# Edge sorting beside the network: work between sweeps moved into them, in-group ranks by sums of signs

**Trace summary.** The page is one execution under the profiler, slowest core; times in us unless marked ns, Lnnn a source line. Parts: engine busy times, 40 slices in busy tenths (PEclk is TensorE's granted clock), DMA queues, the critical chain, the costliest instruction groups (busy, mean ns, idle before and its releaser), DMA issues. The chain is left out here.

```text
span 5253.9 us, 72046 instructions
## 1 busy us (share of the span) xinstructions
PE 4369.0 (83%) x14426; PEld 2244.0 (43%) x14426; DVE 3922.5 (75%) x8552; ACT 3121.6 (59%) x6420; POOL 3171.7 (60%) x2996
## 2 busy tenths in 40 slices
PE   3999979999995999958888688884999995776665
PEld 1444434444442444424443344432555553444443
DVE  4888858888886988957777899994777773555554
ACT  2777746666663666637777455552777773444443
POOL 3766645555552766643332566653777776777776
PEclk9999989999997999979999899997999997767766
DMA  3777854455543766647886677744655552222221
GB/s 75 167 162 167 169 114 101 99 103 103 102 93 82 156 152 150 140 93 190 205 206 153 153 174 176 170 105 104 162 160 157 157 158 77 53 55 54 55 54 42
DMA packets 1548381, 663.39 MB, mean 126 GB/s; under 512 B 1276482, under 2 KB 1367633, under 8 KB 1547950
## 3 DMA queue, kind: packets, MB, share of 16 engines
q1 hardware_dynamic: 1454302, 524.51, 44.0%
q0 software_dynamic: 93824, 136.24, 10.6%
HBM read 430.83 MB, written 235.44 MB: 127 GB/s over the span
## 5 line engine op out<-in xcount | busy, mean ns | idle before, releaser
L608 POOL DMA_INDIRECT edge_sr<-table,edge_s_idx x784 | 800.1, 1021 | 733.1 <-DMA edge_s_idx<-src_row 456.1
L636 PE MATMUL bank<-dense__hT,ones 128*128 128x512 f32 x1568 | 800.6, 604 | 32.7 <-ACT dense__hT L1195 31.5
L1198 ACT ACTIVATE dense__inv<-bank,eps 128x512 f32<-128x512 f32 x784 | 537.3, 686 | 291.9 <-PE bank L636 291.0
L1195 ACT ACTIVATE dense__hT<-dense__z 128x512 f32<-128x512 f32 x784 | 490.4, 625 | 274.9 <-DVE dense__z L1225 272.1
L613 POOL DMA_INDIRECT record<-rank_rec,rank_rank x392 | 434.8, 1109 | 343.5 <-DVE rank_rank L926 238.1
L1225 DVE SCALAR_TENSOR_TENSOR dense__z<-bank,centred_col,dense__xc 128x512 f32<-128x512 f32 x588 | 435.1, 741 | 261.7 <-PE bank L636 255.8
L636 PE MATMUL bank<-dense__xT,w_upd_x 128*128 128x512 f32 x392 | 220.3, 645 | 266.1 <-DVE dense__xT L1214 250.0
L636 PEld LDWEIGHTS bank<-dense__hT,ones 128*128 128x128 f32 x1568 | 279.4, 193 | 331.5 <-issue 255.9
L608 POOL DMA_INDIRECT msg_tr<-in_x_dram,msg_t_idx x196 | 186.7, 953 | 362.2 <-DMA msg_t_idx<-dst_gather_idx 261.8
L1192 ACT ACTIVATE dense__hT<-bank,c_sage_b 128x512 f32<-128x512 f32 x196 | 134.6, 687 | 352.5 <-PE bank L636 352.4
L608 POOL DMA_INDIRECT chain_xr<-in_x_dram,chain_idx x196 | 195.7, 998 | 159.0 <-DMA chain_idx<-src_gather_idx 110.0
(11 more groups left out here) (338 smaller groups left out, 11765.0 us busy)
## 6 DMA issues: line engine op xcount, KB each, us to landing
dense__xr<-in_x_dram SPq DMA_DIRECT2D x784, 64.0 KB
edge_tr<-table SPq DMA_DIRECT2D x196, 256.0 KB
edge_scale<-edge_rows SPq DMA_DIRECT2D x196, 256.0 KB
out_dram<-dense__xr SPq DMA_DIRECT2D x592, 64.0 KB
table<-chain_h SPq DMA_DIRECT2D x98, 256.0 KB
dense__free<-free_rows SPq DMA_DIRECT2D x196, 128.0 KB
edge_mask<-same_rows SPq DMA_DIRECT2D x196, 128.0 KB
table<-edge_tr SPq DMA_DIRECT2D x98, 256.0 KB
```

The source lines that it names most:

```text
L608: pool.indirect_dma_start(out=rows_out, out_offset=None, in_=source, in_offset=bass.IndirectOffsetOnAxis(ap=idx[:, j:j + 1], axis=0)).then ...
L636: ins = nc.tensor.matmul(target[:], weight[:], xT[:], start=(n == 0), stop=(n == len(terms) - 1))
L1195: ins = nc.scalar.activation(hT[b][:], z[b][:], ACT.Square)
L1198: ins = nc.scalar.activation(inv[b][:], bank[:], ACT.Abs_reciprocal_sqrt, bias=eps[:], scale=1.0 / D)
```

**Old kernel.**

- median of the runs: 5258.61 us
- profiled execution, its time: 5255.62 us
- its span: 5253.9 us
- busy: PE, DVE, ACT, POOL: 4369.0, 3922.5, 3121.6, 3171.7 us
- granted TensorE clock, mean: 0.916

**Task.**

```python
edge_index = jnp.stack([src, dst])          # 25,000 edges sorted by dst, x is 100,000 x 128
x = _layernorm(x + _L0_gnn_ref(x, edge_index, edge_attr_128, ...))   # messages, summed by dst, update
x = _layernorm(x + _L1_gnn_ref(x, edge_index, ...))                  # two mean-aggregating layers
x = _layernorm(x + _L2_gnn_ref(x, edge_index, edge_weight, ...))     # two degree-scaled layers
x = _layernorm(x + _L3_gnn_ref(x, edge_index, ...))                  # batch norm, softmax attention summed by src
```

**Patch.** Five pieces move from blocks of their own into the sweeps, ahead of an engine's timetable (`first`), or, for the source rows and first records, into the lookup stream of the message sweep. The histogram of pass 1 waits for the digits made at the start of its sweep. The count of equal digits before an edge, four compares on VectorE, becomes four ScalarE sums of sign(own key - key) over the group's 512 keys, with key = digit x 512 + place; half the sum is added to a base that is lowered by the count of smaller digits. The keys are loaded for all partitions (float32). The message stream's addition of the bias moves from GpSimd to VectorE. Node groups per sweep go from (50, 36, 27, 47, 36) to (36, 36, 27, 47, 50), the last number being that of the edges 3 sweep, whose edge groups have five slots instead of six, and its node groups five instead of four.

```diff
-        def sweep(*streams):
+        def sweep(*streams, first={}):
...
                 @block.vector
                 def _(dve):
+                    for piece in first.get("dve", ()):
+                        piece(dve)
                     run_turns(dve, "dve", streams)
...
+            def act_part(act, step, k, b):
+
+                j = int(step[-1])
+                if j:
+                    act.wait_ge(*AC.done(f"under{j - 1}", k, b))
+                else:
+                    act.wait_ge(*LD.all(k, b))
+                nc.scalar.activation(signs[b][:], key[b][:], ACT.Sign, bias=own[b][:, j:j + 1], scale=-1.0,
+                                     accum_out=under[b][:, j:j + 1]).then_inc(AC.sem[b], 1)
...
-                    nc.vector.scalar_tensor_tensor(out=same[b][:], in0=dig[b][:], scalar=dig_col[b][:, j:j + 1],
-                                                   in1=earlier[:, j, :], op0=ALU.is_equal, op1=ALU.mult,
-                                                   accum_out=inner[b][:, j:j + 1]).then_inc(DV.sem[b], 1)
...
+                    dve.wait_ge(*AC.done(f"under{J - 1}", k, b))
+                    nc.vector.scalar_tensor_tensor(out=above[b][:], in0=under[b][:], scalar=0.5, in1=bank[:, 0:2 * J:2],
+                                                   op0=ALU.mult, op1=ALU.add).then_inc(DV.sem[b], 1)
...
-        dense_shares = (50, 36, 27, 47, DG - 160)
+        dense_shares = (36, 36, 27, 47, DG - 146)
...
-        bin_bases(0, LO_CHUNKS)
...
+            bases = bin_bases(part, 0, LO_CHUNKS)
...
+                  first=bases)
...
+                  hist_stream(part, lanes[10:15], 1, HI_CHUNKS, after=(digits_out, 48)),
+                  first=both(highs, late_places(part)))
...
+            sweep(timed(edge_stream(part, lanes[0:5], ring, 3), 0,
...
+                  first=sorted_lists(part))
...
+            sweep(attention_stream(part, lanes[many], bank[many]), first=batch_norm(part))
```

More of the change, by code:

```diff
@@ L288, in build @@
         dst_gather_idx = dram("dst_gather_idx", [EP], I32)
-        src_found = dram("src_found", [EP], I32)
+        own_row = dram("own_row", [EP], I32)
         src_row = dram("src_row", [EP], I32)
         dst_out_idx = dram("dst_out_idx", [EP], I32)
-        digit = [dram(f"digit{n}", [EP]) for n in range(2)]
+        key_row = [dram(f"key_row{n}", [EP]) for n in range(2)]
+        own_key = [dram(f"own_key{n}", [EP]) for n in range(2)]
         digit_row = [dram(f"digit_row{n}", [EP], F16) for n in range(2)]
@@ L481, in build @@
             int_total = tile("int_total", I32)
-            int_out = [tile(f"int_out{n}", I32) for n in range(4)]
+            int_out = [tile(f"int_out{n}", I32) for n in range(5)]
             tail_rows = part.enter_context(nc.sbuf_tensor("tail_rows", [1, 2, EG], F32))
@@ L712, in _ @@
                 def _(pool):
+                    for piece in first.get("pool", ()):
+                        piece(pool)
                     run_turns(pool, "pool", streams)
@@ L716, in _ @@
                 def _(pe):
+                    for piece in first.get("pe", ()):
+                        piece(pe)
                     run_turns(pe, "pe", streams)
@@ L720, in _ @@
                 def _(act):
+                    for piece in first.get("act", ()):
+                        piece(act)
                     run_turns(act, "act", streams)
@@ L780, in src_found_stream, with field @@
             slots = len(lanes)
-            idx, val = tiles(part, "own_end", slots, "idx", "val", shape=(J,), dt=I32)
+            idx, found, own, end, row_of = tiles(part, "own_end", slots, "idx", "found", "own", "end", "row", shape=(J,), dt=I32)
+            pick, = tiles(part, "own_end", slots, "pick", shape=(J,))
+            rec, = tiles(part, "own_end", slots, "rec", shape=(J * 4,), dt=I32)
             IX = Steps(lanes, "listed", ["idx"], 16)
+            LD = Steps(lanes, "loaded", ["own", "end"], 16)
             GA = Steps(lanes, "gathered", [f"slot{j}" for j in range(J)], 16)
-            ST = Steps(lanes, "stored", ["found"], 16)
+            DV = Steps(lanes, "dve_done", ["high", "far", "pick", "row", "field"])
+            AC = Steps(lanes, "act_done", ["source", "end"])
+            ST = Steps(lanes, "stored", ["row", "record"], 16)
+            def field(b, n):
+                return rec[b][:].rearrange("p (j f) -> p f j", f=4)[:, n, :]
             def free(sp, k, b):
@@ L794, in sp_part @@
                     sp.dma_start(idx[b][:], dram_vec(src_pad, row)).then_inc(IX.sem[b], 16)
+                    sp.dma_start(own[b][:], dram_vec(own_row, row)).then_inc(LD.sem[b], 16)
+                    sp.dma_start(end[b][:], dram_vec(sorted_dst_row, row)).then_inc(LD.sem[b], 16)
                 elif step == "store":
-                    wait_alone(sp, *GA.all(k, b))
-                    sp.dma_start(dram_vec(src_found, row), val[b][:]).then_inc(ST.sem[b], 16)
+                    wait_alone(sp, *DV.done("field", k, b))
+                    wait_alone(sp, *AC.done("end", k, b))
+                    sp.dma_start(dram_vec(src_row, row), row_of[b][:]).then_inc(ST.sem[b], 16)
+                    sp.dma_start(record[0][bass.ds(row, GR), :].rearrange("(p j) f -> p (j f)", j=J), rec[b][:])\
+                      .then_inc(ST.sem[b], 16)
             def pool_part(pool, step, k, b):
@@ L801, in pool_part @@
                 for j in range(J):
-                    gather(pool, val[b][:, j:j + 1], idx[b], slot_of, j, GA.sem[b])
-            return Stream(lanes, EG, [("sp", "load", 3), ("pool", "gather", 8), ("sp", "store", 3)],
-                          {"sp": sp_part, "pool": pool_part, "free": free}, (IX, GA, ST))
+                    gather(pool, found[b][:, j:j + 1], idx[b], slot_of, j, GA.sem[b])
+            def act_part(act, step, k, b):
+                if step == "source":
+                    act.wait_ge(*IX.all(k, b))
+                    ins = nc.scalar.activation(field(b, 1), idx[b][:], ACT.Copy)
+                elif step == "end":
+                    act.wait_ge(*LD.all(k, b))
+                    ins = nc.scalar.activation(field(b, 3), end[b][:], ACT.Copy)
+                ins.then_inc(AC.sem[b], 1)
@@ new lines, in dve_part @@
+            def dve_part(dve, step, k, b):
+                if step == "high":
+                    dve.wait_ge(*IX.all(k, b))
+                    ins = nc.vector.tensor_scalar(field(b, 0), idx[b][:], LO.bit_length() - 1, None, ALU.logical_shift_right)
+                elif step == "far":
+                    dve.wait_ge(*GA.all(k, b))
+                    dve.wait_ge(*LD.all(k, b))
+                    ins = nc.vector.tensor_tensor(pick[b][:], found[b][:], own[b][:], ALU.subtract)
+                elif step == "pick":
+                    dve.wait_ge(*DV.done("far", k, b))
+                    ins = nc.vector.scalar_tensor_tensor(out=pick[b][:], in0=found[b][:], scalar=0.0, in1=pick[b][:],
+                                                         op0=ALU.is_ge, op1=ALU.mult)
+                elif step in ("row", "field"):
+                    dve.wait_ge(*DV.done("pick", k, b))
+                    ins = nc.vector.tensor_tensor(row_of[b][:] if step == "row" else field(b, 2), pick[b][:], own[b][:], ALU.add)
+                ins.then_inc(DV.sem[b], 1)
@@ L825, in sp_part @@
                     free(sp, k - 1, b)
+                elif after:
+                    sp.wait_ge(*after)
                 load_digits(sp, n, dig[b], group_row(slots, k, b), LD.sem[b])
@@ L837, in hist_stream @@
             return Stream(lanes, EG, [("sp", "load", 4)] + [("dve", f"count{c}", 2) for c in range(chunks)],
[L838 to L878, removed]
@@ new lines, in hist_stream, with bin_bases, dve_first, pe_first @@
+                          {"sp": sp_part, "dve": dve_part, "free": free}, (LD, DV), phase=0.5 if after else 0.0)
+        def bin_bases(part, n, chunks):
+            sums = part.enter_context(nc.sbuf_tensor(f"bin_sums{n}", [P, chunks, EG], F32))
+            ones_g = part.enter_context(nc.sbuf_tensor(f"ones_g{n}", [P, EG], F32))
+            lower = part.enter_context(nc.sbuf_tensor(f"lower{n}", [P, chunks], F32))
+            totals = part.enter_context(nc.sbuf_tensor(f"totals{n}", [P, chunks], F32))
+            whole = part.enter_context(nc.sbuf_tensor(f"whole{n}", [P, chunks, EG], I32))
+            high = part.enter_context(nc.sbuf_tensor(f"high{n}", [P, chunks, EG], I32))
+            low = part.enter_context(nc.sbuf_tensor(f"low{n}", [P, chunks, EG], I32))
+            def dve_first(dve):
+                link(dve, nc.vector.memset(ones_g[:], 1.0))
+                for c in range(chunks):
+                    link(dve, nc.vector.tensor_tensor_scan(sums[:, c, :], ones_g[:], hist[:, c, :], 0.0,
+                                                           ALU.mult, ALU.add))
+                    link(dve, nc.vector.tensor_tensor(first[:, c, :], sums[:, c, :], hist[:, c, :], ALU.subtract))
```

(135 more changed lines are left out.)

228 lines of the change are left out of this document (67 added, 161 removed).

**After the run.** New time over old: 0.9746, so faster.

The changed kernel took 5124.98 us, the median of four runs (5113.58 to 5131.02), against 5256.07 us for the kernel before in the same job: ratio 0.9746, 95% interval 0.9723 to 0.9768. That is 131 us less. The profiled execution has a span of 5111.8 us.

The account below looks back on a forecast made before the run. TensorE was taken to pace the sweeps, with three engines in step in the second rank sweep. 5258.6 - 70 (seams) - 137 (message) + 77 (second rank) - 15 (first rank) = 5114; predicted 5115 us, range 5055 to 5185.

Parts of the forecast that it names:

- The seams: Blocks between sweeps, 76 us in all: ending them leaves some 6 us in front of a sweep, gain 70 us.
- Digits and late places: Work left in front of a sweep after the blocks end: about 10 us, hidden by the first loads.
- The sorted lists: In front of a sweep: transfers hold ScalarE and VectorE 17 to 20 us, some 6 us longer than the first loads.
- The message sweep: TensorE sets its pace; fourteen node groups leave, taking 144 us, some idle stays: gain 137 us.
- The second rank sweep: Takes fourteen node groups, loses VectorE compares, gets signs on ScalarE: about 746 us instead of 669, loss 77.
- three engines in step: Second rank sweep: TensorE 679 us, ScalarE 651 and VectorE 573 busy, together taking about 746 us.
- The relief of VectorE: Both rank sweeps: four compares a group and their reads leave VectorE, 161 us a sweep.
- The first rank sweep: TensorE would be held 582, ScalarE 546, VectorE 399 of its 668 us: gain about 15.
- A sign with its sum: Rank sweeps, on ScalarE: 0.62 + 0.19 us each, as the squares with sums, 160 us a sweep.
- The way to slower: Rank sweeps: each sign costs two table loads, 1000 us on ScalarE, about 5750 us; slower given 0.04.

**Why the prediction was right, and where its terms were not.**

**The main cause.** The time came from the sweeps that share the engines, and not from ending the blocks between them. In the traces the message sweep became 125 us shorter when fourteen node groups left it (931.6 to 806.9), and the second rank sweep, which took them, only 43 us longer (669 to 712). It could take them so cheaply because VectorE had given its compares to ScalarE and because its slots and chain times were new, as the kernels between the two ends show. With only the moved pieces, the lookup stream's new work, the key loads, the moved bias and the other sweeps' new chain times left of the change, the kernel took 5253.2 us against 5260.2 (ratio 0.9991, interval 0.9981 to 1.0001). With the counts then on ScalarE as sums of signs it took 5226.4, with five edge and five node slots and new chain times in the second rank sweep 5188.1, and with the fourteen node groups moved into that sweep, which is the whole change, 5125.0: steps of 27, 38 and 63 us (from three jobs, in which the kernel before took 5260.2, 5253.6 and 5256.1). Taken from the other end, giving the counts back to VectorE alone cost 51 us.

**The time.** 5115 us was forecast and 5125.0 measured, inside the range, at a ratio of 0.9746. The sum came out by errors that cancel, which is luck in part: the seams gave less and the message sweep 12 us less than forecast, the second rank sweep cost 34 us less and the first gave 7 more.

**The seams: 70 us forecast; the step that failed.** The prediction took the 76 us of blocks as gone but for 6, since the pieces would hide behind the first loads. The blocks are gone, but edges 2 and edges 4, with the same work and without the old blocks behind them, became 10 and 24 us longer (573 to 583 and 809 to 833), and the setup 5. With the pieces in blocks of their own again, 64 us of blocks, the kernel took 5149.1 us, 24 more than 5125.0, so running them beside the loads is worth 24 us, and edges 4 then took 814.5 us: 18 of its 24 us are the sorted lists inside it, whose block takes 19. How much of the rest is due to the new chain times is not shown. "Digits and late places, about 10 us, hidden" failed: ScalarE's first work in edges 2 came 26.6 us after the sweep's first load (2152.85 to 2179.49), where before it came 13.3 after (2327.85 to 2341.10), since ScalarE waits for its own transfers ahead of its timetable. The sorted lists were to hold ScalarE for 17 to 20 us; in a block of their own they take 19, but beside the loads ScalarE's first work came 29.9 us after their first transfer (32.9 with the block and the loads one after the other). Beside the sweep's loads the small transfers land later: VectorE waited 13.4 us for the reloaded lists there and 6.0 in the block of its own.

**The message sweep: 137 us less forecast.** It fell from 931.6 to 806.9 us, 125 less, without the blocks behind it. TensorE's work fell by 146 us (895.5 to 749.8), as forecast (144). But 36 node groups in five slots end after eight of the ten rounds of the message groups, and TensorE is busy 66.7 and 52.1 of 80.6 us in the last two tenths, where it is full in the one before:

```profile
1265.00:1345.70 80.70, 80.70 (x233) 38.96 (x232) 73.03 (x215) 58.06 (x117) 37.95 (x37) 1.00 0.50 94
1345.70:1426.30 80.60, 66.66 (x203) 32.04 (x202) 72.27 (x271) 40.43 (x92) 56.49 (x55) 0.96 0.53 115
1426.30:1507.00 80.70, 52.14 (x156) 24.32 (x154) 62.81 (x253) 27.95 (x59) 35.53 (x34) 0.86 0.32 73
```

**The second rank sweep: 77 us more forecast.** It went from 669 us without its block to 712, 43 more. The sums of busy time were near (TensorE 679 forecast, 662 measured; VectorE 573 and 604; ScalarE 651 and 602). The term was mis-sized by 34 us, half of it work and half idle time: three engines in step were expected to leave TensorE busy 91% of the time, and it was 93%, on 17 us less work. What the prediction did not see is that the old sweep was held by its slots or chain times too (the two were changed together): with the signs on ScalarE, but the six edge and four node slots and chain times of before and the old shares, it took 672 us, with TensorE waiting 50 us on node groups' first transposes; with five and five slots, new chain times and the same groups 640 us, though its last two rounds had no node groups; with fourteen more groups to fill those, 712. So a moved group cost 5.1 us there and gave 8.4 us in the message sweep.

**The compares moved to ScalarE.** The relief of VectorE was read rightly: with the counts on VectorE, and all else as changed, VectorE is busy in all of each middle tenth of the second rank sweep (75.1 of 75.1 us), which then takes 751 us instead of 712. The first rank sweep was to gain 15 us and went from 668 to 646; with the counts on VectorE it took 659. A sign with its sum was priced at 0.62 + 0.19 us from the squares and took 0.724 + 0.201. The Trainium skill, "ScalarE: Activation LUTs", section "What ACT_TABLE_LOAD costs", says that each operand read from a per-partition pointer adds about 93 ns to an activation; the trace agrees nearly (724 ns with the own key as bias, 625 for the squares, which have none).

**The way to slower did not come.** The prediction's way to slower was two table loads for each sign, some 1000 us on ScalarE and about 5750 us in all (its own terms add up to about 5900). The signs brought no table load: the two groups of 48 in the attention sweep stand before and after, at 1283 ns each, and the sweeps with signs have none. The Trainium skill, "ScalarE activation tables: per-element evaluation and per-set limits", section "What a function is on this engine", says that two functions in one set need no switch; the trace fits that, though no row names the set.

**What stays open.** In the four variants of the changed kernel with the old node shares edges 2 took 600 to 607 us, against 583 to 588 in the changed kernel and in the one with the counts on VectorE, with as many groups and bytes (the kernel before, with the old shares and an earlier start, took 582); so some 17 us of what the shares are worth in the traces lie in a sweep whose number of groups they leave alone. How much the float32 keys, 256 KB a group, cost was not isolated: with the old shares, slots and counts the second rank sweep took 684 us, against 669 before, at a DMA share of 0.73 instead of 0.68 (without its old block). The bias moved to VectorE and the lookup stream's new work were not undone either: with the old shares the message sweep took 924 us, against 932 before.

**What to carry to other kernels.**

Ending a block between two pipelined sweeps is worth what truly overlaps with the next sweep's loads, not the block's length (here 24 of 64 us): price what it holds on each engine ahead of the first real work, with transfers at the length that they have beside the loads. Before work is moved between sweeps, count the rounds of each stream (groups over slots): a sweep whose streams end in different rounds has idle rounds that can be filled cheaply, and one in which no engine is full may be held by its slots or its timetable. Let an engine that has to start a sweep not wait for a store of its own first (8.4 and 5.8 us here; that ending this wait would gain as much was not run). An undo of one part of such a change measures that part in the slots that the others left, so undo them in sequence as well.

**What the runs showed that was not expected.**

Small transfers issued ahead of a sweep are slower beside the sweep's first loads: the same three stores and reload took 6.1 us instead of 3.3, and ScalarE came free 29.9 us after the first transfer, against 32.9 us with block and loads one after the other; edges 4 became 18 us longer with a piece inside it whose block takes 19. With no compute engine full, the second rank sweep was 32 us slower with six edge and four node slots and their chain times than with five and five and the new ones (672 against 640 us), although its streams then ended in the same round.
